# Store of q and loads of the convolution's taps, each in three transfers by partition range

## What was changed

Each load of `bands` but the first three (one for each taps tensor) becomes three transfers: partitions 32 to 95, every second partition of 0 to 31, and every second of 96 to 127. The other 32 partitions are not loaded again: their taps are zeros in every slot, and the first loads, still whole, put them there. The store of q becomes three transfers as well, of partitions 0 to 31, 32 to 95 and 96 to 127, all of its bytes. The counts waited for follow.

```diff
+USED = (slice(CORE, CORE + BR * 8), slice(BELOW, BELOW + QUADRANT, 2), slice(ABOVE, ABOVE + QUADRANT, 2))
+
+
+def load_used_taps(sp, args, keep, h, s):
+
+    for used in USED:
+        sp.dma_start(keep["bands"][s][used], args["bands"][bass.ds(s * HEADS + h, 1), used, :].rearrange("g p t -> (g p) t")).then_inc(keep["taps_loaded"][s], 16)
...
+        Q_PARTS = (slice(0, QUADRANT), slice(QUADRANT, P - QUADRANT), slice(P - QUADRANT, P))
...
                     if past(n, 1):
                         sp.wait_ge(dw_mm, PAIRS * n)
-                    load_taps(sp, args, keep, hl, sl)
+                        load_used_taps(sp, args, keep, hl, sl)
                     if not past(n, 1):
+                        load_taps(sp, args, keep, hl, sl)
...
                     sp.wait_ge(pw_out, HEAD_CHUNKS * h + CHUNKS)
-                    sp.dma_start(qa_dram[bass.ds(h, 1), :, :].rearrange("h m t -> (h m) t"), staged[2]).then_inc(q_stored, 16)
+                    for rows in Q_PARTS:
+                        sp.dma_start(qa_dram[bass.ds(h, 1), rows, :].rearrange("h m t -> (h m) t"), staged[2][rows]).then_inc(q_stored, 16)
...
-            sp.wait_ge(q_stored, 16 * HEADS)
+            sp.wait_ge(q_stored, 16 * len(Q_PARTS) * HEADS)
...
-                    pe.wait_ge(taps_loaded[s], 16 * (h + 1))
+                    pe.wait_ge(taps_loaded[s], 16 * (len(USED) * h + 1))
...
-                        act.wait_ge(q_stored, 16 * h)
+                        act.wait_ge(q_stored, 16 * len(Q_PARTS) * h)
```

## The program it belongs to

```python
def _L1_conv_ref(x, w_qkv, w_dw, w_pw, w_proj, bn_gamma, bn_beta, bn_mean, bn_var):
    B, C, H, W = x.shape
    qkv = jnp.einsum('oc,bchw->bohw', w_qkv, x)
    dw = jax.lax.conv_general_dilated(qkv, w_dw, window_strides=(1, 1), padding=[(2, 2), (2, 2)],
                                      dimension_numbers=('NCHW', 'OIHW', 'NCHW'), feature_group_count=qkv.shape[1])
    G, O, I = w_pw.shape
    agg = jnp.einsum('goi,bgihw->bgohw', w_pw, dw.reshape(B, G, I, H, W)).reshape(B, G * O, H, W)
    ms = jnp.concatenate([qkv, agg], axis=1)
    att = _relu_linear_att(ms, H, W)
    p = jnp.einsum('oc,bchw->bohw', w_proj, att)
    inv = bn_gamma / jnp.sqrt(bn_var + BN_EPS)
    p = p * inv[None, :, None, None] + (bn_beta - bn_mean * inv)[None, :, None, None]
    return x + p
```

## The kernel as it stood

| | us |
|---|---|
| median of three runs | 1293.81 |
| the three runs | 1286.66, 1293.83, 1293.81 |
| the profiled execution's own time | 1286.13 |
| its span | 1284.4 |
| mean granted TensorE clock, share of full speed | 0.924 |
| TensorE busy in the span | 1080.2 (84%) |
| VectorE / ScalarE / GpSimd busy | 760.4 / 538.0 / 677.8 |
| moved by DMA | 299.13 MB, mean 233 GB/s |

### Its profile

One profiled execution on the slowest core, in us unless ns is written; L12 is line 12 of the kernel. 1 busy time (PEld: TensorE's weight loads), 2 busy tenths in 40 slices (PEclk: granted clock), 3 DMA queues, 4 the chain that ended last, 5 costly groups with the idle time before them and its releaser, 6 DMA issues. The chain is left out here.

```text
span 1284.4 us, 43746 instructions
## 1 busy us (share of the span) xinstructions
PE 1080.2 (84%) x15975; PEld 781.4 (61%) x15975; DVE 760.4 (59%) x1497; ACT 538.0 (42%) x975; POOL 677.8 (53%) x872
## 2 busy tenths in 40 slices
PE   5999999998896487587777677778876889999998
PEld 4888888887785254354454444445543666666665
DVE  6888888887785334243343333334333468888887
ACT  4888888886784011121121121112111244444443
POOL 5878787877785533142332322333222136666666
PEclk9999999999998688797898888899887989999999
DMA  3577867868876999999999999999999547666773
GB/s 104 150 230 211 238 204 233 240 196 241 259 231 191 263 274 280 262 249 288 265 278 278 243 296 258 274 272 288 271 275 265 171 139 213 214 208 210 216 210 129
DMA packets 219237, 299.13 MB, mean 233 GB/s; under 512 B 24928, under 2 KB 165248, under 8 KB 206848
## 3 DMA queue, kind: packets, MB, share of 16 engines
q1 hardware_dynamic: 196672, 248.37, 66.5%
q10 hardware_dynamic: 9024, 37.06, 11.4%
q0 software_dynamic: 13504, 13.20, 4.7%
HBM read 197.77 MB, written 100.66 MB: 232 GB/s over the span
## 5 line engine op out<-in xcount | busy, mean ns | idle before, releaser
L878 PE MATMUL ps_dw<-window,bands 128*32 128x256 f32 x3072 | 225.9, 422 | 133.0 <-DMA window<-raw_qkv 120.1
L176 POOL DMA_DIRECT2D window<-raw_qkv x96 | 56.0, 583 | 361.1 <-PE ps_dw L878 345.0
L1317 POOL TENSOR_TENSOR q_scaled_lo<-q_scaled,q_scaled_hi 128x512 fp32r<-128x512 f32 x128 | 161.1, 1280 | 120.2 <-ACT q_scaled_hi L1284 120.2
L878 PEld LDWEIGHTS ps_dw<-window,bands 128*32 128x32 f32 x3072 | 91.9, 117 | 209.6 <-issue 171.2
L596 POOL TENSOR_TENSOR v<-raw_stage,consts 128x128 f32<-128x128 f32 x256 | 125.8, 528 | 73.8 <-issue 37.2
L515 DVE COPY raw_stage<-ps_qkv 128x384 f32 (+1 forms) x128 | 110.0, 859 | 51.9 <-PE ps_qkv L428 51.9
L1064 DVE COPY raw_stage<-ps_dw 128x512 f32<-128x512 f32 x128 | 88.0, 688 | 84.1 <-PE ps_dw L878 84.1
L180 POOL DMA_DIRECT2D window<-raw_qkv x188 | 115.2, 613 | 20.6 <-issue 4.9
L1284 ACT CAST q_scaled_hi<-q_scaled 128x512 fp32r<-128x512 f32 x128 | 76.4, 619 | 117.7 <-DVE q_scaled L1342 117.7
L986 ACT ACTIVATE raw_stage<-ps_pw 128x512 f32<-128x512 f32 x64 | 38.3, 599 | 198.2 <-PE ps_pw L915 193.6
L1066 DVE COPY raw_stage<-ps_dw 128x512 f32<-128x512 f32 x64 | 44.2, 690 | 124.0 <-PE ps_dw L878 124.0
(11 more groups left out here) (153 smaller groups left out, 2409.9 us busy)
## 6 DMA issues: line engine op xcount, KB each, us to landing
window<-raw_qkv SPq DMA_DIRECT2D x92, 512.0 KB, 19.7
raw_qkv<-raw_stage SPq DMA_DIRECT2D x45, 1024.0 KB, 5.5
window<-raw_qkv SPq DMA_DIRECT2D x92, 384.0 KB, 22.2
window<-raw_qkv ACTq DMA_DIRECT2D x92, 224.0 KB
x_in<-in_x SPq DMA_DIRECT2D x64, 256.0 KB, 3.2
x_steps<-x SPq DMA_DIRECT2D x64, 256.0 KB, 2.1
q_aggregated<-raw_stage SPq DMA_DIRECT2D x16, 1024.0 KB, 14.6
raw_stage<-q_aggregated SPq DMA_DIRECT2D x64, 256.0 KB, 3.4
```

The lines of the kernel that those rows point to most:

```text
L878: mm = pe.matmul(ps_dw[k % 2][g * QUADRANT:(g + 1) * QUADRANT, c, :], bands[s][:, at:at + QUADRANT], pixels, start=True, stop=True)
L1317: pool.tensor_tensor(qs_lo[:, jb % 4, s, :], qs[:, jb % 2, s, :], qs_hi[:, jb % 4, s, :].bitcast(F32), ALU.subtract).then_inc(qs_lo_done, 1)
```

## Measured

Run time went up by 0.84%.

The changed kernel takes 1302.42 us, the median of 11 runs (1292.19 to 1310.26), against 1293.39 us before, also of 11 runs (1283.89 to 1298.39). The ratio is 1.0084, with an interval of 1.0054 to 1.0114: slower by a little under 1%.

The account below looks back on a forecast made before the run. The prediction took the 16 transfer engines to bound the depthwise convolution. From 1293.8 us it took 5.5 (taps' bytes) and 4.4 (store of q), and added 4.3 (more transfers): about 1288 us, range 1270 to 1304.

Parts of the forecast that it names:

- the second stage is bound by the DMA engines: Depthwise convolution, about 420 to 1020 us: 16 transfer engines taken whole, share 1.01 to 1.02; savings shorten it nearly one for one.
- The bytes of the taps: In the convolution stage, 45 loads of taps lose a quarter of 128 KB, 1.47 MB; at 269 GB/s 5.5 us saved.
- the price of more transfers: In the convolution stage, 122 more transfers, each with its completion, at most 71 ns each, 8.7 us; half taken, 4.3 us.
- The prediction's strongest counter-case: In the convolution stage, small transfers of taps cost their fixed time several times over, 0.15 us each, 18 us; about 1305 us.
- two more issues ahead of the core loads delay nothing: SyncE's queue: a taps issue takes 0.34 us, then 5 to 15 us sleep; two more ahead of a window load cost nothing.
- The gain hoped for in the store of q: Store of q, 16 heads: running more evenly over the partitions may save 0.27 us each, 4.4 us, more bound than price.

## Looking back

### Why the prediction was wrong

The forecast was 1288 us, 5.8 us faster. Measured were 1302.42 against 1293.39 us, 9 us slower: the way was wrong, and that the time still lies inside the forecast range of 1270 to 1304 is owed to the range's width. The main cause is that transfers of SyncE's queue were cut by partition in a stage that runs at the rate of the 16 DMA engines, and the engines then moved less in the same time, 257 GB/s where they had moved 269 in the middle of the stage, and 256 where they had moved 276 at its end. Either cut alone brings about the whole loss. The taps alone in three transfers, a quarter of their bytes saved, gave 1.0096 of the time before (1.0058 to 1.0134), and with no byte saved 1.0138 (1.0089 to 1.0187); the store of q alone in three gave 1.0073 (1.0044 to 1.0102); the whole change gave 1.0084.

1. That the second stage is bound by the DMA engines was right. Their share of the stretches from 480 to 960 us stayed at 1.00 to 1.02 after the change, nearly all of the difference lies in that stage, and it shows as a rate: 269, 269 and 276 GB/s before, 260, 257 and 256 after. TensorE's share in it isn't nothing in these two traces. From its first to its last matmul of the convolution it was busy 445.0 us before and 456.3 after, for as many matmuls, and idle 153.4 and 164.8, of which waits for window loads were 120.1 and 127.2. Its granted clock in the three stretches was 0.86, 0.85 and 0.87 before and 0.85, 0.85 and 0.83 after, means between the two levels of 1.2 and 2.4 GHz. So half of the stage's 22.7 us more shows as busy time of TensorE, at a granted clock that was 0.86 over the stage before and 0.84 after. That this follows from the slower loads, and doesn't add to them, is argued: with the taps alone in three, SyncE's queue had packets under way all the time but 0.02%, and the rate was lower all the same, 264, 259 and 258 GB/s.

2. The bytes of the taps, forecast at 5.5 us, are borne out as far as the runs can tell. Three whole ranges cost 1.0138 and three parts without the unused partitions 1.0096, a difference of 0.0042 or 5.4 us, with intervals that overlap. The packet records agree: with the taps alone in three and the unused partitions left out, the taps' packets from 480 to 960 us took 263 us of engine time instead of 356, 5.9 us less on each of 16 engines.

3. The step that failed is the price of more transfers. It was taken from a mean small packet, 71 ns at most and half of that in the sum, 4.3 us for 122 transfers. The packet of a completion indeed takes only 13 ns in the trace, but what a transfer costs isn't its own packets. With the taps in three transfers and no byte saved the time rose by 18 us, from 1292.02 to 1310.40: 0.2 us for each of the 90 further transfers, nearly three times the bound of 71 ns. In the trace of the changed kernel the time is in other packets: those of 8 KB took 480 ns instead of 454, those of 7 KB in ScalarE's queue 459 instead of 447. The prediction's strongest counter-case, small transfers that cost 0.15 us each and end the kernel at 1305 us, was nearer in size. Its mechanism, a fixed cost of each small transfer, isn't shown: two parts of the taps cost no less than three.

4. That the taps' loss comes with the cutting, whatever the partitions of the parts, is shown by three runs: three whole ranges 1.0138, three strided parts of 64, 32 and 32 partitions 1.0114 (1.0079 to 1.0148), two halves 1.0183 (1.0141 to 1.0226). Three pieces of columns left it undecided, with a ratio of 1.0034 (0.9981 to 1.0087) and a median of 1304.96 against 1292.02 us, and there the smaller packets alone took 9.4 us more of each engine. It isn't a price per piece alone, since two parts cost no less than three.

5. The prediction held that two more issues ahead of the core loads delay nothing. For the taps alone the runs bear it out: with them in three, SyncE's queue had no packet under way in 0.02% of the time from 480 to 960 us, against 0.15% before, and yet the loss was there. With the taps' three transfers put behind the core loads the kernel was no better (1.0137, 1.0094 to 1.0180), though TensorE then waited for the taps. In the trace of the whole change it holds less well. The taps hold SyncE for 2.0 us instead of 0.34, and the queue was empty for 1.6% of the same time, 7.8 us; right after a store, from 701.8 to 705.3 us, for 2.2 us while SyncE was still issuing taps and core loads. The share of all engines stayed at 1.00 to 1.02 even so. What it cost isn't known.

6. The gain hoped for in the store of q, 4.4 us from a more even use of the partitions, is the second term that failed. It came out as a loss: the store alone in three ranges took 1301.04 us against 1290.58, ratio 1.0073 (1.0044 to 1.0102). The gain came from the mean rates of two queues whose packets and partners differ, 15.8 and 18.2 KB per us and engine, which the text itself called a bound. The store's own packets were faster than either before the change, 368 ns for 8 KB or 22 KB per us, so there was little for evenness to win. Three pieces of columns cost nothing that shows (1.0016, 0.9984 to 1.0048), so in the store it is the ranges that cost and not the number of transfers. Two halves lie between (1.0038, 1.0009 to 1.0067). A theory that one-sided parts were to blame foresaw at least 1.007 for the halves, and failed.

Three things stay open. The two losses don't add: the store alone and the taps alone make 1.0073 and 1.0096, together 1.0084. Why cutting the taps slows the other packets wasn't isolated; a run that leaves the taps whole and adds transfers that nobody needs, which would separate the further transfer from the shorter parts, wasn't made. Nor do the slower packets, read from one trace of each kernel, line up with the losses: the core loads' packets of 8 KB took 472 ns before, 475 with the store in columns (1.0016), but 492 with the store in halves (1.0038) and 479 with the taps in strided parts (1.0114). And why the ranges hurt the store isn't known.

The Trainium skill, in "DMA: Bandwidth & Descriptors", section "Rules for kernel authors", advises against two transfers to disjoint partition halves, since both spread over all 16 engines anyway, and says to merge small transfers, those under 64 KB being mostly overhead. The runs agree in kind: halves of the taps, 64 KB each, gave 1.0183, and halves of the store, 512 KB each, 1.0038. The same page, in "Queues, rings and completion order", says that an engine goes round its queues and changes only at packet boundaries. No run here shows how that acts on the queues beside the one whose transfers are cut.

### What to carry to other kernels

Where the DMA engines are full, don't cut a small transfer in parts to save a few of its bytes: leaving out a quarter of 128 KB brought about 5 us over 45 loads, a difference that is not clear of noise, and cutting it in three cost 18. Read a stage's DMA share and GB/s together; a share that stays at 1 while the rate falls is a loss that no single transfer's row shows, nor its time to land, which got shorter here. Time each half of a two-part change alone, since here losses of 0.7% and 1.0% made 0.8% together, and neither half was the harmless one.

### What the runs showed of the hardware

- A completion's packet took 13 ns, yet 90 further transfers cost 18 us in a stage with full engines, 0.2 us each, and 45 further ones (halves) cost 19 us.
- Packets of 8 KB in one queue took 368 ns in a store and 472 ns in the loads of the same kernel. Taps of 128 KB in packets of 256 and 512 bytes took 508 us of engine time where packets of 1 KB took 356.
- The same kernel spreads by 1.7% from run to run here (1281.56 to 1303.95 us in 23 runs of the kernel before), so that one trace of each side overstated the difference by more than a factor of two (24 us against 9).
- A store of 128 partitions x 8 KB in three pieces of columns, on every partition each, was as good as one transfer (1.0016), and in three ranges of partitions it wasn't (1.0073).
